# Late accumulator loads and final stores split between the DMA queues of SP and ACT

**Trace summary.** How to read it: one execution, slowest core, us unless ns; L and a number is a source line. 1 busy time by engine, 2 the same in 40 slices (tenths; PEclk the granted TensorE clock), 3 DMA queues, 4 the chain that set the end, 5 groups by cost and what they waited for, 6 DMA issues and landing times.

```text
span 643.1 us, 12034 instructions
## 1 busy us (share of the span) xinstructions
PE 571.2 (89%) x3796; PEld 484.3 (75%) x3796; DVE 402.7 (63%) x1733; ACT 301.2 (47%) x810; POOL 407.6 (63%) x392
## 2 busy tenths in 40 slices
PE   4997999999997877999999799999999999999700
PEld 3885788788787774788788546679999999999700
DVE  3796688888886896688888653334344444444317
ACT  2654566666664553566666332214444444444300
POOL 3762137777777777747777777723767676777620
PEclk9999999999998997999999999999999999999955
DMA  8999146666554930244445001137999999999769
GB/s 245 306 211 184 58 129 189 191 191 190 161 155 141 320 103 7 59 120 118 118 117 215 0 18 35 33 101 219 273 304 284 299 295 296 296 290 292 177 173 362
DMA packets 99893, 116.99 MB, mean 182 GB/s; under 512 B 14225, under 2 KB 82130, under 8 KB 99832
## 3 DMA queue, kind: packets, MB, share of 16 engines
q1 hardware_dynamic: 76024, 102.98, 52.1%
q0 software_dynamic: 23808, 13.26, 12.4%
HBM read 84.25 MB, written 49.26 MB: 208 GB/s over the span
## 4 chain that ended last, share of the span: by engine, by line
PE 66%; POOL 11%; DVE 10%; issue 5%; DMA 4%; ACT 3%; SPq 0%; POOLq 0%; DVEq 0%
PE ps L816 16%; PE ps L685 13%; PE ps L711 12%; POOL slots L543 10%; PE ps L826 8%; PE ps L705 6%; PE ps L609 2%; PE ps L806 1%; PE ps L834 1%; DVE rsn L1017 1%; DMA out<-yr,tok 1%; PE ps L635 1%; DMA bo_all<-bo 1%; DVE x3T L1356 1%; DMA pT<-out 1%
## 5 line engine op out<-in xcount | busy, mean ns | idle before, releaser
L543 POOL DMA_INDIRECT slots<-rows,idx x256 | 251.0, 980 | 104.7 <-issue 76.2
L557 POOL DMA_INDIRECT out<-yr,tok x80 | 123.9, 1548 | 68.0 <-issue 33.6
L816 PE MATMUL ps<-xeT,EWT 128*128 128x160 f32 x768 | 115.0, 299 | 0.4 <-ACT xeT L975 0.4
L816 PEld LDWEIGHTS ps<-xeT,EWT 128*128 128x128 f32 x768 | 106.3, 190 | 0.6 <-ACT xeT L975 0.6
L685 PE MATMUL ps<-KT,q2T 128*128 128x512 f32 (+1 forms) x256 | 104.5, 532 | 0.0
L711 PE MATMUL ps<-V,pT 128*128 128x128 f32 (+1 forms) x832 | 99.1, 276 | 0.0
L711 PEld LDWEIGHTS ps<-V,pT 128*128 128x128 f32 (+1 forms) x832 | 96.4, 193 | 0.0
L1323 DVE TENSOR_TENSOR g<-sil,ps 128x480 f32<-128x480 f32 x64 | 41.9, 654 | 77.6 <-PE ps L816 60.3
L936 ACT ACTIVATE pT<-ps 128x512 f32<-128x512 f32 (+1 forms) x128 | 58.9, 515 | 25.0 <-PE ps L705 25.0
L685 PEld LDWEIGHTS ps<-KT,q2T 128*128 128x128 f32 x256 | 45.0, 195 | 32.9 <-issue 32.8
L954 ACT ACTIVATE pe<-ps,nmx 128x1024 f32<-128x1024 f32 x64 | 59.1, 928 | 15.3 <-DVE nmx L1241 14.7
(11 more groups left out here) (156 smaller groups left out, 914.2 us busy)
## 6 DMA issues: line engine op xcount, KB each, us to landing
EWT<-ew SPq DMA_DIRECT2D x64, 576.0 KB, 5.0
KT<-ctxT SPq DMA_DIRECT2D x16, 800.5 KB, 5.2
V<-ctxN SPq DMA_DIRECT2D x16, 768.0 KB
slots<-blank SPq DMA_DIRECT2D x2, 3860.0 KB, 33.9
er<-slots SPq DMA_DIRECT2D x16, 482.5 KB, 5.6
out<-zero SPq DMA_DIRECT2D x1, 6464.0 KB
slots<-rows,idx POOLq DMA_INDIRECT x256, 2.1
out<-pe SPq DMA_DIRECT2D x8, 256.0 KB, 2.2
```

The lines of the kernel that those rows point to most:

```text
L543: pool.indirect_dma_start(slots, bass.IndirectOffsetOnAxis(ap=idx[:, r, k:k + 1], axis=0), rows[:, r, :], None, bounds_check=last_slot, oo ...
L557: pool.indirect_dma_start(out, bass.IndirectOffsetOnAxis(ap=tok4[:, q % YRING, c:c + 1], axis=0), yr[:, q % YRING, c, :], None, bounds_che ...
L816: last = mm(ps[:, bank + p, j * CAP:(j + 1) * CAP], EWT[:, e % WRING, f0 + j * P:f0 + (j + 1) * P], xeT[:, (e // 4) % 2, at:at + CAP], sta ...
```

**Timings so far.**

| what | before |
|---|---|
| time, median of 3 | 643.12 us (642.74 to 645.37) |
| the profiled execution's own time | 644.98 us |
| its span in the profile | 643.1 us |
| PE busy | 571.2 us (89%) |
| VectorE busy | 402.7 us (63%) |
| hardware DMA queue (q1) | 102.98 MB, 52.1% of 16 engines' span |
| software DMA queue (q0) | 13.26 MB, 12.4% |
| chain that ended last, DVE's share | 10% |
| chain that ended last, DMA's share | 4% |

**Computes.**

```python
x = x + attn(layernorm(x))
x = x + xattn(layernorm(x), ctx_1024, ctx_1024, prefix_k, prefix_v)
h = layernorm(x)
combined = jnp.zeros((T, H)).at[st].add(y)     # y: gated expert outputs, 8 rows for a token
return x + (shared_out(h) + combined)
```

**Modification.** ACT issues one of the three late loads of each part, from accumulator 0 for even parts and accumulator 1 for odd ones, after waiting itself for all the indirect adds. SP issues the other two. ACT stores the even parts and SP the odd ones. Sizes, addresses, adds and semaphores stay as they were; the early loads remain on SP.

```diff
             for j in range(PARTS):
-                for acc in range(3):
-                    load_part(acc, j, f_late)
+                for acc in range(1 + j % 2, 3 + j % 2):
+                    load_part(acc % 3, j, f_late)
             final = out[0:TOKENS, :].rearrange("(p r) c -> p (r c)", p=P)
-            for j in range(PARTS):
+            for j in range(1, PARTS, 2):
                 sp.wait_ge(f_sum, j + 1)
                 sp.dma_start(final[:, j * PART:(j + 1) * PART], part(0, j)).then_inc(f_out, 16)
             sp.wait_ge(f_out, 16 * PARTS)
@@ in the block of ACT (scalar), after its last activation
+            def load_late(acc, j):
+                src = out[acc * SECOND:acc * SECOND + TOKENS, :].rearrange("(p r) c -> p (r c)", p=P)
+                act.dma_start(part(acc, j), src[:, j * PART:(j + 1) * PART]).then_inc(f_late[j], 16)
+
+            for c in range(CHUNKS):
+                act.wait_ge(e_add[c], 16 * QUADS)
+            for j in range(PARTS):
+                load_late(j % 2, j)
+            final = out[0:TOKENS, :].rearrange("(p r) c -> p (r c)", p=P)
+            for j in range(0, PARTS, 2):
+                act.wait_ge(f_sum, j + 1)
+                act.dma_start(final[:, j * PART:(j + 1) * PART], part(0, j)).then_inc(f_out, 16)
```

**Predicted.** The tail was taken as bound by VectorE's gapless adds, with full DMA engines a second bound of nearly equal length. With -0.7 us at the start and about +0.5 us from the order, 643.1 becomes 642.9 us, range 641.2 to 644.7.

**Effect.** About level: a run takes 0.25% more time than it did.

| | before | after |
|---|---|---|
| time, median of 17 runs on the same chip | 644.50 us (642.74 to 645.59) | 646.16 us (644.18 to 647.75) |
| ratio, 95% interval | | 1.0025 (1.0015 to 1.0035) |
| span of the profiled execution | 643.1 us | 642.3 us |

The change made the kernel 1.7 us slower, a quarter of a per cent. The profiled execution of after is the quickest of its 17 (644.18 us), and its span is even shorter than that of before. The spans can't be compared: this execution reached the tail 2.1 us earlier (first late load at 615.68, before 617.76), ahead of anything that was changed. The difference, 1.3 us, lies inside the interval of the timed runs (1.0 to 2.3 us).

What follows compares the result with a forecast made beforehand.

Steps and rivals of the forecast that it cites:

- Within 0.5%: Whole kernel: time after the change within 0.5% of before, chance 0.85; faster by more had 0.08, slower by more 0.07.
- The sign: Whole kernel: the change was forecast to make it slightly faster, from 643.1 to 642.9 us.
- The bound: Last 25 us: VectorE adds without a gap, 1.96 us a part, above full DMA engines needing 21 us; load issue doesn't limit.
- The start: Start of the tail: part 0's loads issued sooner and queues filling better let VectorE begin 0.5 to 1 us earlier; counted -0.7 us.
- The order: Early parts of the tail: ACT's loads run ahead, VectorE may wait, and stores pass loads still due; about +0.5 us.
- the slower case: Tail: 2.6 us a part for the first four parts costs 2.6 us, stores another 1.3; 647.0 us, chance of slower 0.07.
- the likeliest case: Tail: -0.7 us at the start and about +0.5 us from the order give 642.9 us; within 0.5% had chance 0.85.
- The stores ahead of loads: Tail: stores on ACT's queue take 0.65 us each from loads still due; 1.3 us in the slower case.
- The end: After the last add starts: the last store is issued at once, span ends 3.3 us later; no change was priced.

**Why the prediction was wrong.**

The kernel was predicted to be 0.2 us faster and is 1.7 us slower (ratio 1.0025, interval 1.0015 to 1.0035), at 646.16 us outside the range of 641.2 to 644.7. A part of that miss is the level: before, 643.12 us in its first three runs, has a median of 644.50 over 17, 1.4 us more; without that the change would stand at 644.8, at the edge of the range. Within 0.5%, the outcome that was given most of the chance, is where it fell. The sign is a miss by itself.

The main cause of the slowdown is the unequal dealing of the loads over queues that share equally. From 621 to 630 us SP's queue moved 1.74 MB and ACT's 1.75 MB, although every part needs two loads from SP and one from ACT. At that rate SP's two loads for a part, 0.524 MB, take 2.7 us, against 1.96 us of adds, so VectorE waited 0.94 + 0.89 + 0.63 + 0.22 = 2.68 us ahead of parts 1 to 4, where before it never waited after its first add. Splitting the loads alone, with all stores back on SP, gave 1.0020 (1.0003 to 1.0036) and waits of 1.97 us ahead of parts 1 to 3. In the change, too, hardly a store had moved on ACT's queue while VectorE waited for parts 1 to 3: up to 629.8 us that queue had moved 2.22 MB, of which its eight loads are 2.10. Dealing the same 24 loads alternately, 12 to each queue in the order of need, with the stores as in the change, turned the loss into a gain: 0.9982 (0.9967 to 0.9997), with 1.22 us of waits; its profile also began its adds 0.8 us sooner than that of the change, so not all of its gain need be the waits. Giving ACT the eight loads needed last made it worse: 1.0067 (1.0046 to 1.0089), waits of 5.0 us.

The Trainium skill, page "DMA: Bandwidth & Descriptors", section "Queues, rings and completion order", says that each DMA engine goes round the queues that have work for it, a packet at a time. By that rule two queues with packets alike would move alike as long as both have work; the 951 and 954 packets, 1.74 and 1.75 MB, agree.

Step by step:

- The bound. That issuing a load every 0.48 us (0.51 on average over the 24) is not what the tail waits for, and that the adds of VectorE and the full DMA engines (399 to 405 GB/s) run side by side at nearly the same length: right. This is probably also why a shift of bandwidth between parts, with no change of the total, shows in the time.
- The start, forecast at -0.7 us. The first add came 6.22 us after the first load's issue before, and 5.64 us after with the change: -0.6 in these two profiles. It is not settled: with the loads on SP exactly as before and only the stores split it was 5.76 us, with only the loads split 6.13, and with the loads dealt alternately 4.83, though there part 0's three loads are dealt over the queues as in the change. So profiles with the same dealing of part 0 lie 0.5 to 1.3 us apart. The Trainium skill, page "DMA: Bandwidth & Descriptors", section "Issuing engines are not separate DMA queues", says that issuing from several engines saves only the issue time. The runs here don't tell that saving from the scatter, and they add a loss, by the order in which the loads then arrive.
- The order, forecast at "about +0.5 us". This is the term that failed. The order is that in which loads arrive once ACT's third of them runs ahead, with what stores ahead of loads cost. The prediction had the mechanism, four transfers or 2.6 us for a part against 1.96 us of adds, and it worked out (2.6 - 1.96) x 4 = 2.6 us, but for the slower case only; the likeliest case got +0.5 with no row behind it. Between the first add and the start of the last it measured +2.8 us, 2.68 of them waits. Nothing in the profile of before spoke for less: the adds had no slack to give, as VectorE ran without a gap after its first add.
- The stores ahead of loads, in the slower case +1.3 us. With the stores split alone VectorE waited 1.82 us in the profile, mostly on the later parts, but the timed ratio was 1.0006 (0.9992 to 1.0021). So such a cost exists, and a part of it may come back at the end. In the change itself there was no wait ahead of parts 5 to 7, where it would show, and only 0.22 us ahead of part 4. How much of the change's 1.7 us is the stores' is left open; with the stores split alone the interval allows from nothing to 1.4 us.
- The end, not in the sum. From the start of the last add to the end of the span took 4.04 us before and 3.11 us after; the last store landed 2.9 us after its issue before, and 2.0 us after it with the change. Before, the DMA engines were full up to 641 us, past the last add; with the change they were mostly idle from 638 us on (154 GB/s from 638 to 640), so the last store met less ahead of it. That gave 0.9 us back, and is why 2.8 us of delay cost 1.3 in the profiles (the -0.6 of the start is the rest). The other runs in which VectorE was held up ended alike: 3.12 us with only the loads split, 3.15 with only the stores split, 3.11 with the last eight loads on ACT. The slower case, 647.0 us, lacked this term too, and the start's.

**What to carry to other kernels.**

A second DMA queue didn't add bandwidth where the engines were full (397 GB/s with two queues, 399 with one), it changed who gets it. For transfers like these, 256 KB each, count for each stage what it needs from each queue, and take equal shares of bytes as long as both have work. Deal transfers over queues in the order in which they are needed, and in equal bytes; a queue with less to do runs ahead and takes the bandwidth from what is waited for. Order and equal bytes were changed together in the run that gained; with 16 loads and 8, the order alone moved the ratio from 1.0025 to 1.0067. Where a term of the sum has a price from the rows, put that price into the likeliest case, not only into the rival.

**What the runs showed of the hardware.**

Two busy queues with transfers of 256 KB shared the 16 engines to about 1% by bytes: 1.74 and 1.75 MB in 9 us with the change, 1.81 and 1.83 MB in 10 us where ACT had the last eight loads, 1.86 and 1.87 MB in 10 us with alternate dealing.

A single store on the other queue did not start at once. With only the stores split, ACT issued the first at 624.89 us; from 624.8 to 626.8 its queue moved nothing, from 626.8 to 628.8 only 0.04 MB, and 0.23 MB from 628.8 to 630.8, while SP's queue moved 0.78, 0.77 and 0.58 MB. So its bytes moved some 4 us after its issue, yet ahead of SP's last loads, issued up to 628.87. This is one store in one profile, and what held it back was not tried.
